# Graph attention: truncated values read by halves, two edge groups instead of three, three signs on VectorE

## Chip, cores and metric

One core of one Trainium2 chip. The metric is device microseconds for the whole program, as the median of several runs.

## What is computed

x is 2048 x 512, adj 2048 x 2048, 16 heads of 32 columns. A graph attention layer is followed by a gated feed-forward layer.

```python
seq = (x @ W_seq).reshape(N, H, DH)                       # x: the layer-normed rows
scores = leaky_relu(score1[:, :, None] + score2[:, None, :], 0.2)
attn = softmax(scores + (1.0 - adj)[None] * -65500.0, axis=-1)
hidden = einsum('hij,jhd->ihd', attn, seq).reshape(N, 512)
x = x + elu(hidden @ W_out + b_out)
x = x + ffn(layernorm(x))                                 # entmax gate, two factored products, gelu
```

## The kernel before

The exponential of a leaky score factors into a row part and a column part on each side of zero, so attention is two masked sums per head: one over the edges with a score below zero, one over those above. Per head there are 16 tiles of 128 source rows, cut in 8 groups of two. ScalarE writes the signs of a tile (VectorE those of two tiles); VectorE ands them with the edges for the mask below, and xors that with the edges for the mask above. In three of the 8 groups (the edge groups) no second mask is made: TensorE multiplies the whole edge tile by the values above and subtracts the masked part with a sign-turned copy of the values. The masks are fp8 weights; the values, three bf16 parts that add up to the fp32 value, are the moving operand. VectorE cuts three groups of the next head before it empties the 8 banks of this one into `sums`; the ring of masks holds four groups. GpSimd scales and adds the sums of an earlier head (`combine`) and weighs the values of a later one (`weigh`), which VectorE then splits in parts.

Of the kernel before, what the change touches and what calls it, by code (L numbers as in the profile page):

```python
# [32 lines left out]
def gat_ffn(nc, x, adj_t, w_seq, a1, a2, w_out, b_out, proj, c1, win1, wout1_t, c2, win2, wout2_t, out):  # L33
# [12 lines left out]
    EDGE = 8.0  # L46

# [13 lines left out]
    SIGN_ON_DVE = (1, 10)  # L61
# [4 lines left out]
    EDGE_FIRST, EDGE_STEP = 1, 3  # L66
# [4 lines left out]
    SLOTS = 2 * T + N_EDGE  # L71
# [7 lines left out]
    with ExitStack() as ctx:  # L79
        def sem(name):  # L80
            return ctx.enter_context(nc.semaphore(name))
# [41 lines left out]
        vals = [place(f"vals{i}", [P, SLOTS, PART, DV], BF16) for i in range(2)]  # L123
        weighted = place("weighted", [P, T, 2, DV])
        residue = place("residue", [P, T, 2, DV])
# [3 lines left out]
        rden = place("rden", [P, T])  # L129
        scale_n = [place(f"scale_n{i}", [P, T, 2]) for i in range(2)]  # L130

        SMALL_AT = at[0]

# [5 lines left out]
        WEIGHTED_AT = VALS_AT + 2 * -(-2 * SLOTS * SIDE // 32) * 32  # L139
        w_seq_sb = place("w_seq_sb", [P, KD, D], F32, SIGNS_AT)  # L140
        s1_t = place("s1_t", [H, N], F32, SIGNS_AT + 4 * KD * D)
        adj_stage = place("adj_stage", [P, 2, N], F32, MASKS_AT)
        wa_prod = place("wa_prod", [P, 2, KD, D], F32, S1_AT)
# [4 lines left out]
        assert at[0] <= WEIGHTED_AT  # L148
        at[0] = WEIGHTED_AT
        w_seq_hi = place("w_seq_hi", [P, KD, D], F32R)  # L150
        w_seq_lo = place("w_seq_lo", [P, KD, D], F32R)
# [9 lines left out]
        shifted = place("shifted", [P, 3, T, H])  # L161

# [155 lines left out]
        weights_ready = sem("weights_ready")  # L318

# [84 lines left out]
        def _(sp):  # L404
# [13 lines left out]
            with sp.Fori(1, T // 2) as tp:  # L418
                for i in range(2):

                    sp.wait_ge(edges_ready, 2 * tp + i - 1)
                    sp.sem_inc(sp_passed_waits)
                    sp.dma_start(adj_stage[:, i, :], adj_view[bass.ds(2 * tp + i, 1)].rearrange("a p n -> (a p) n"))\
                        .then_inc(adj_in[i], 16)
# [94 lines left out]
        def weigh(engine, h):  # L519

            wt = weight[:, :, bass.ds(h, 1), :].rearrange("p t a s -> p t (a s)")
            engine.tensor_tensor(  # L522
                weighted[:, :, :, 0:DH], seq[:, :, bass.ds(DH * h, DH)].unsqueeze(2).to_broadcast([P, T, 2, DH]),
                wt.unsqueeze(3).to_broadcast([P, T, 2, DH]), ALU.mult).then_inc(weighted_ready, 1)
            engine.tensor_copy(weighted[:, :, :, DH], wt).then_inc(weighted_ready, 1)
# [3 lines left out]
        def _(pool):  # L529
# [31 lines left out]
            def last_group_started(h):  # L561
                pool.wait_ge(bank_passed, BANKS * (GROUPS_FREE + NG * h + NG - 1) + 1)

            def weigh_ahead(h):
                pool.wait_ge(vals_ready, h)
                weigh(nc.gpsimd, h)

            pool.wait_ge(weights_ready, 4)
            pool.wait_ge(seq_ready, 2 + T)
            weigh_ahead(1)  # L570
            last_group_started(0)
            weigh_ahead(2)
            with pool.Fori(0, H // 2 - 2) as hp:
                for i in range(2):
                    last_group_started(2 * hp + i + 1)
                    combine(2 * hp + i, i)
                    weigh_ahead(2 * hp + i + 3)
            for h in range(H - 4, H - 1):
                last_group_started(h + 1)
                combine(h, h % 2)  # L580
                if h + 3 < H:
                    weigh_ahead(h + 3)
# [38 lines left out]
        def _(act):  # L621
# [13 lines left out]
            def adj_tile(tp, i):  # L635
                act.wait_ge(adj_in[i], 16 * tp + 16)
                nc.scalar.activation(edges[:, bass.ds(2 * tp + i, 1), :].rearrange("p a n -> p (a n)"), adj_stage[:, i, :],
                                     ACT.Copy, scale=EDGE).then_inc(edges_ready, 1)

# [10 lines left out]
            for q in range(C):  # L650
                if 0 < q < C - 1:
                    deviation(q + 1)
                with act.Fori(q * TPC // 2, (q + 1) * TPC // 2 - (q == C - 1)) as tp:
                    for i in range(2):
                        copy_xn_hi(2 * tp + i + 1, 1 - i)
                        evict_seq(2 * tp + i, i)
                        adj_tile(tp, i)
# [160 lines left out]
        def _(dve):  # L818
# [102 lines left out]
            SPLIT, SCALE = 4, 3  # L921

            def split_values(h, i, base):

                v = vals[i][:, 0:2 * T]
                w = weighted[:].rearrange("p t s d -> p (t s) d")
                r = residue[:].rearrange("p t s d -> p (t s) d")
                dve.wait_ge(weighted_ready, 2 * (h + 1))
                nc.vector.tensor_copy(v[:, :, 0, :], w).then_inc(dve_step, 1)
                dve.wait_ge(dve_step, base + 1)  # L930
                nc.vector.tensor_tensor(r, w, v[:, :, 0, :], ALU.subtract).then_inc(dve_step, 1)
                dve.wait_ge(dve_step, base + 2)
                nc.vector.tensor_copy(v[:, :, 1, :], r).then_inc(dve_step, 1)
                dve.wait_ge(dve_step, base + 3)
                nc.vector.tensor_tensor(v[:, :, 2, :], r, v[:, :, 1, :], ALU.subtract).then_inc(dve_step, 1)
                dve.wait_ge(dve_step, base + 4)
                over_zero = v.rearrange("p (g f) a d -> p g f (a d)", f=2 * GROUP)[:, EDGE_FIRST:NG:EDGE_STEP, 1:2 * GROUP:2, :]
                minus = vals[i][:, 2 * T:SLOTS].rearrange("p (g f) a d -> p g f (a d)", f=GROUP)
                nc.vector.tensor_scalar(minus, over_zero, -1.0, None, ALU.mult).then_inc(vals_ready, 1)

            def cut_pair(h, i, g):

                dve.wait_ge(bank_passed, BANKS * (NG * h + g + 1))
                js = range(g * GROUP, (g + 1) * GROUP)
                pair = slice(js[0], js[-1] + 1)
                ring = slice(js[0] % RING, js[-1] % RING + 1)
                for j in js:
                    if j in SIGN_ON_DVE:
                        dve.wait_ge(neg_cut, T * h + j + 1)
                        nc.vector.tensor_scalar(signs[:, j % SIGNS, :], s1_bc[i][:], neg_s2[:, j, bass.ds(h, 1)], EDGE,  # L950
                                                ALU.is_lt, ALU.mult).then_inc(signs_dve, 1)
                for j in js:
                    if j in SIGN_ON_DVE:
                        dve.wait_ge(signs_dve, N_DVE * h + up_to(SIGN_ON_DVE, j))
                dve.wait_ge(signs_act, N_ACT * h + up_to(act_tiles, js[-1]))
                nc.vector.tensor_tensor(masks[:, ring, 0, :].bitcast(I32), edges[:, pair, :].bitcast(I32),  # L956
                                        signs[:, ring, :].bitcast(I32), ALU.bitwise_and).then_inc(neg_cut, GROUP)
                if g in pos_groups:
                    dve.wait_ge(neg_cut, SIGNS + T * h + js[-1] + 1)
                    nc.vector.tensor_tensor(masks[:, ring, 1, :].bitcast(I32), edges[:, pair, :].bitcast(I32),  # L960
                                            masks[:, ring, 0, :].bitcast(I32), ALU.bitwise_xor).then_inc(pos_cut, 1)
# [26 lines left out]
            dve.wait_ge(weights_ready, 2)  # L988
            dve.wait_ge(seq_ready, 2 + T)
            weigh(nc.vector, 0)  # L990
# [313 lines left out]
        def _(pe):  # L1304
# [51 lines left out]
            def flat_slot(v, slot):  # L1356
                return v[:, slot].rearrange("p a d -> p (a d)")

            def group(h, i, g):
# [6 lines left out]
                for b in range(BANKS):  # L1366
# [4 lines left out]
                    for j in js:  # L1371
                        for q in range(Q_PER_BANK):
# [5 lines left out]
                            if g in pos_groups:  # L1378
                                mm(below, neg, flat_slot(vals[i], 2 * j), start=first, stop=last, skip_group_check=True)  # L1379
                                m = mm(above, masks[:, j % RING, 1, n].bitcast(F8), flat_slot(vals[i], 2 * j + 1), start=False,  # L1380
                                       stop=last, skip_group_check=True)
                            else:
                                minus = 2 * T + edge_tiles.index(j)
                                mm(both.rearrange("p (s c) -> p s c", s=2), neg,  # L1384
                                   vals[i][:, 2 * j:minus + 1:minus - 2 * j].rearrange("p s a d -> p s (a d)"),
                                   start=first, stop=last, skip_group_check=True)
                                m = mm(above, edges[:, j, n].bitcast(F8), flat_slot(vals[i], 2 * j + 1), start=False, stop=last,  # L1387
                                       skip_group_check=True)
# [223 lines left out]
```

## Time and profile before

| what | before |
|---|---|
| median of 3 runs | 993.76 us (991.96 to 994.79) |
| profiled execution | 991.98 us, span 990.1 us |
| TensorE matmul busy | 868.1 us (88%) |
| VectorE busy | 728.5 us (74%) |
| ScalarE busy | 596.1 us (60%) |
| GpSimd busy | 156.9 us (16%) |
| granted TensorE clock, mean | 0.944 |
| 300 to 540 us: VectorE busy, all its groups | 233 us of 240 |
| 300 to 540 us: mean of a sign on VectorE (L950) | 1283 ns |
| 300 to 540 us: mean of a subtraction in the split (L931, L935) | 1259 and 1258 ns |
| 300 to 540 us: mean of the copy with the sign turned (L939) | 474 ns |

Busy shares are means over stages with different limits. The 16 heads of attention fill about half of the span; the stretch from 300 to 540 us, used below, lies wholly inside them. PEld are the weight loads, which overlap the matmuls.

### The profile page before, as it was taken

To read this page: it belongs to the slowest core of one execution; us is meant where nothing else is said; L and a number is where in the kernel's file an instruction comes from. 1 tells how busy PE (TensorE), PEld (TensorE's weight loads), DVE (VectorE), ACT (ScalarE), POOL (GpSimd) and SP (SyncE) were. 2 spreads that over 40 slices of the span, in tenths; PEclk is the share of its full clock that TensorE was granted. 3 is DMA by queue.
4 is the path that set the end of the run, shared out by engine and by line. 5 is a ranking of instruction groups with operands and counts; after the bars stand their busy time and mean duration, and the time that the engine had idled before them with its cause. 6 is when DMAs were issued, how large, how long until landed. Compare 5 with 4: busy or idle time off the path is not lost.

```text
span 990.1 us, 25032 instructions
## 1 busy us (share of the span) xinstructions
PE 868.1 (88%) x10064; PEld 777.6 (79%) x10064; DVE 728.5 (74%) x1052; ACT 596.1 (60%) x464; POOL 156.9 (16%) x91
## 2 busy tenths in 40 slices
PE   2898489888898888988889895889898899999997
PEld 1787489888898888988889885567677678787875
DVE  6543798999999999999999995374763765464643
ACT  1567899888988889788898870265442421212120
POOL 4000111122201222022220213031111000000000
PEclk9899689999999999999999998798877999999999
DMA  7476111011110111101111012532011000000001
GB/s 298 141 247 244 55 44 45 4 44 46 44 45 3 44 46 44 45 3 44 46 44 45 3 45 60 191 128 75 32 33 43 1 1 25 18 21 21 12 32 43
DMA packets 20106, 59.56 MB, mean 60 GB/s; under 512 B 2946, under 2 KB 5602, under 8 KB 16163
## 3 DMA queue, kind: packets, MB, share of 16 engines
q1 hardware_dynamic: 20002, 57.98, 16.5%
q8 instruction: 90, 1.47, 0.6%
q14 instruction: 14, 0.11, 0.0%
HBM read 49.45 MB, written 4.33 MB: 54 GB/s over the span
## 4 chain that ended last, share of the span: by engine, by line
PE 73%; DVE 12%; issue 7%; ACT 4%; DMA 2%; DVEq 1%; ACTq 0%; SPq 0%
PE bank L1379 12%; PE bank L1380 12%; PE bank L1538 9%; PE bank L1551 9%; PE bank L1384 8%; DVE masks L956 5%; PE bank L1387 4%; PE bank L1412 4%; PE bank L1446 3%; PE bank L1322 3%; ACT signs L667 3%; PE bank L1520 2%; PE bank L1456 2%; DVE sums L968 1%; PE bank L1327 1%
## 5 line engine op out<-in xcount | busy, mean ns | idle before, releaser
L667 ACT ACTIVATE signs<-s_bc,s 128x2048 int8<-128x2048 f32 x224 | 427.6, 1989 | 60.6 <-DVE masks L956 57.4
L1379 PE MATMUL bank<-vals,masks 128*128 128x99 bf16 x2560 | 255.5, 210 | 58.4 <-DVE sums L968 42.9
L1379 PEld LDWEIGHTS bank<-vals,masks 128*128 128x128 fp8e4 x2560 | 240.1, 100 | 65.6 <-issue 61.1
L1380 PE MATMUL bank<-vals,masks 128*128 128x99 bf16 x2560 | 255.6, 212 | 0.0
L1380 PEld LDWEIGHTS bank<-vals,masks 128*128 128x128 fp8e4 x2560 | 240.8, 98 | 0.0
L1384 PE MATMUL bank<-vals,masks 128*128 128x198 bf16 x1536 | 206.9, 249 | 0.0
L1387 PE MATMUL bank<-vals,edges 128*128 128x99 bf16 x1536 | 204.8, 206 | 0.0
L956 DVE TENSOR_TENSOR masks<-edges,signs 128x1024 int32<-128x1024 int32 x128 | 180.5, 1420 | 13.7 <-DVE signs L950 4.7
L1387 PEld LDWEIGHTS bank<-vals,edges 128*128 128x128 fp8e4 x1536 | 149.0, 97 | 0.0
L1384 PEld LDWEIGHTS bank<-vals,masks 128*128 128x128 fp8e4 x1536 | 147.9, 96 | 0.3
L797 ACT ACTIVATE h_full<-bank 128x512 f32<-128x512 f32 x64 | 38.3, 598 | 139.3 <-PE bank L1538 134.5
L960 DVE TENSOR_TENSOR masks<-edges,masks 128x1024 int32<-128x1024 int32 x80 | 110.5, 1381 | 2.8
L550 POOL TENSOR_TENSOR sums<-sums,scale_n 128x1024 f32<-128x1024 f32 x15 | 36.5, 2430 | 361.9 <-PE bank L1387 361.9
L1538 PE MATMUL bank<-z_parts,wout_hi 128*128 128x512 f32 (+1 forms) x256 | 90.9, 401 | 2.1 <-DVE z_parts L1229 2.1
L1256 DVE CAST hr_hi<-h_full 128x512 fp32r<-128x512 f32 x64 | 27.3, 426 | 67.7 <-ACT h_full L797 67.7
L968 DVE TENSOR_REDUCE sums<-bank 128x132 f32<-128x396 f32 x128 | 62.6, 556 | 9.1 <-PE bank L1387 9.1
L1538 PEld LDWEIGHTS bank<-z_parts,wout_hi 128*128 128x128 f32 x256 | 48.9, 191 | 15.7 <-issue 6.0
L1551 PE MATMUL bank<-hr_hi,win_hi 128*128 128x512 f32 x128 | 49.9, 390 | 2.7 <-DVE hr_lo L1258 2.7
L1538 PE MATMUL bank<-z_parts,wout_lo 128*128 128x512 f32 (+1 forms) x128 | 50.6, 395 | 0.0
L1551 PE MATMUL bank<-hr_hi,win_lo 128*128 128x512 f32 x128 | 49.8, 389 | 0.0
L1551 PE MATMUL bank<-hr_lo,win_hi 128*128 128x512 f32 x128 | 49.8, 389 | 0.0
L522 POOL TENSOR_TENSOR weighted<-seq,weight 128x1024 f32 (+1 forms) x15 | 43.0, 2864 | 35.1 <-PE bank L1387 26.8
(192 smaller groups left out, 1269.0 us busy)
## 6 DMA issues: line engine op xcount, KB each, us to landing
adj_stage<-in_adj_dram SPq DMA_DIRECT2D x16, 1024.0 KB, 4.9
s_bc<-s_rows SPq DMA_DIRECT2D x14, 1024.0 KB, 4.9
rows<-in_x_dram SPq DMA_DIRECT2D x4, 1024.0 KB, 11.9
x<-in_x_dram SPq DMA_DIRECT2D x4, 1024.0 KB, 6.2
hq<-rows SPq DMA_DIRECT2D x16, 256.0 KB, 3.1
out_dram<-out_rows SPq DMA_DIRECT2D x16, 256.0 KB, 2.0
stage<-in_L_ffn_Win_dram SPq DMA_DIRECT2D x5, 512.0 KB, 3.5
stage<-in_L_ffn_Wout_dram SPq DMA_DIRECT2D x5, 512.0 KB, 3.4
```

Source lines behind the costliest of these rows:

```text
L522: engine.tensor_tensor(weighted[:, :, :, 0:DH], seq[:, :, bass.ds(DH * h, DH)].unsqueeze(2).to_broadcast([P, T, 2, DH]), wt.unsqueeze(3).t ...
L667: nc.scalar.activation(signs[:, j % SIGNS, :], s1_bc[i][:], ACT.Sign, bias=s12[:, j, bass.ds(H + h, 1)]).then_inc(signs_act, 1)
L956: nc.vector.tensor_tensor(masks[:, ring, 0, :].bitcast(I32), edges[:, pair, :].bitcast(I32), signs[:, ring, :].bitcast(I32), ALU.bitwise_a ...
L960: nc.vector.tensor_tensor(masks[:, ring, 1, :].bitcast(I32), edges[:, pair, :].bitcast(I32), masks[:, ring, 0, :].bitcast(I32), ALU.bitwis ...
L968: nc.vector.tensor_reduce(sums[i][:, b * Q_PER_BANK:(b + 1) * Q_PER_BANK].rearrange("p q s d -> p (q s) d"), psum[b][:, 0:2 * Q_PER_BANK * ...
L1379: mm(below, neg, flat_slot(vals[i], 2 * j), start=first, stop=last, skip_group_check=True)
L1380: m = mm(above, masks[:, j % RING, 1, n].bitcast(F8), flat_slot(vals[i], 2 * j + 1), start=False, stop=last, skip_group_check=True)
L1384: mm(both.rearrange("p (s c) -> p s c", s=2), neg, vals[i][:, 2 * j:minus + 1:minus - 2 * j].rearrange("p s a d -> p s (a d)"), start=firs ...
L1387: m = mm(above, edges[:, j, n].bitcast(F8), flat_slot(vals[i], 2 * j + 1), start=False, stop=last, skip_group_check=True)
L1412: mm(psum[2 + i][:, :], left[l][:, k, :], right[r][:, k, :], start=(k == 0 and l == r), stop=False)
L1538: m = mm(psum[1 + o % 3][:, :], left[l][:, k, o * P:(o + 1) * P], z1[s][:, k, :], start=(k == 0 and l == s), stop=(k == KR - 1 and s == 1))
L1551: m = mm(psum[4 + r][:, :], left[l][:, o, r * P:(r + 1) * P], right[s][:], start=(o == 0 and l == s), stop=(o == KO - 1 and s == 1))
```

## The change

The values are kept as fp32 words in three places: the weighed value itself, the value less its upper half, and that less its own upper half. A part is the upper 16 bits of a word, read as bf16 at a step of two; GpSimd weighs directly into the first place. The edge groups become groups 3 and 7, four tiles instead of six. Their edges are stored as -120 instead of 8, so the sign is a bit that the mask's and clears; the sign-turned copy falls away, and the weights of those tiles' values above are turned once in setup. The signs of tiles 3, 8 and 13 are VectorE's, cut one group ahead of their masks. `combine` waits for the cuts that stand ahead of the emptying, and two setup loops are unrolled.

```diff
-    SIGN_ON_DVE = (1, 10)
+    SIGN_ON_DVE = (3, 8, 13)
-    EDGE_FIRST, EDGE_STEP = 1, 3
+    EDGE_FIRST, EDGE_STEP = 3, 4
...
-        vals = [place(f"vals{i}", [P, SLOTS, PART, DV], BF16) for i in range(2)]
-        weighted = place("weighted", [P, T, 2, DV])
-        residue = place("residue", [P, T, 2, DV])
+        vals = [place(f"vals{i}", [P, T, 2, PART, DV]) for i in range(2)]
...
-            with sp.Fori(1, T // 2) as tp:
+            for tp in range(1, T // 2):
...
+        def upper_half(words):
+            return words.bitcast(BF16)[..., 1::2]
+
-        def weigh(engine, h):
+        def weigh(engine, h, i):
             wt = weight[:, :, bass.ds(h, 1), :].rearrange("p t a s -> p t (a s)")
             engine.tensor_tensor(
-                weighted[:, :, :, 0:DH], seq[:, :, bass.ds(DH * h, DH)].unsqueeze(2).to_broadcast([P, T, 2, DH]),
+                vals[i][:, :, :, 0, 0:DH], seq[:, :, bass.ds(DH * h, DH)].unsqueeze(2).to_broadcast([P, T, 2, DH]),
                 wt.unsqueeze(3).to_broadcast([P, T, 2, DH]), ALU.mult).then_inc(weighted_ready, 1)
-            engine.tensor_copy(weighted[:, :, :, DH], wt).then_inc(weighted_ready, 1)
+            engine.tensor_copy(vals[i][:, :, :, 0, DH], wt).then_inc(weighted_ready, 1)
...
-            def last_group_started(h):
-                pool.wait_ge(bank_passed, BANKS * (GROUPS_FREE + NG * h + NG - 1) + 1)
-
-            def weigh_ahead(h):
-                pool.wait_ge(vals_ready, h)
-                weigh(nc.gpsimd, h)
+            def emptying_starts(h):
+                pool.wait_ge(pos_cut, N_POS * (h + 1) + up_to(pos_groups, GROUPS_AHEAD - 1))
+
+            def weigh_ahead(h, i):
+                pool.wait_ge(bank_passed, BANKS * (GROUPS_FREE + NG * (h - 1)))
+                weigh(nc.gpsimd, h, i)
...
                 for i in range(2):
-                    last_group_started(2 * hp + i + 1)
+                    emptying_starts(2 * hp + i + 1)
                     combine(2 * hp + i, i)
-                    weigh_ahead(2 * hp + i + 3)
+                    weigh_ahead(2 * hp + i + 3, 1 - i)
...
-                                     ACT.Copy, scale=EDGE).then_inc(edges_ready, 1)
+                                     ACT.Copy, scale=MINUS_EDGE if 2 * tp + i in edge_tiles else EDGE).then_inc(edges_ready, 1)
...
-                v = vals[i][:, 0:2 * T]
-                w = weighted[:].rearrange("p t s d -> p (t s) d")
-                r = residue[:].rearrange("p t s d -> p (t s) d")
+                v = vals[i][:].rearrange("p t s a d -> p (t s) a d")
                 dve.wait_ge(weighted_ready, 2 * (h + 1))
-                nc.vector.tensor_copy(v[:, :, 0, :], w).then_inc(dve_step, 1)
+                nc.vector.tensor_tensor(v[:, :, 1, :], v[:, :, 0, :], upper_half(v[:, :, 0, :]), ALU.subtract).then_inc(dve_step, 1)
                 dve.wait_ge(dve_step, base + 1)
-                nc.vector.tensor_tensor(r, w, v[:, :, 0, :], ALU.subtract).then_inc(dve_step, 1)
-                dve.wait_ge(dve_step, base + 2)
-                nc.vector.tensor_copy(v[:, :, 1, :], r).then_inc(dve_step, 1)
-                dve.wait_ge(dve_step, base + 3)
-                nc.vector.tensor_tensor(v[:, :, 2, :], r, v[:, :, 1, :], ALU.subtract).then_inc(dve_step, 1)
-                dve.wait_ge(dve_step, base + 4)
-                over_zero = v.rearrange("p (g f) a d -> p g f (a d)", f=2 * GROUP)[:, EDGE_FIRST:NG:EDGE_STEP, 1:2 * GROUP:2, :]
-                minus = vals[i][:, 2 * T:SLOTS].rearrange("p (g f) a d -> p g f (a d)", f=GROUP)
-                nc.vector.tensor_scalar(minus, over_zero, -1.0, None, ALU.mult).then_inc(vals_ready, 1)
+                nc.vector.tensor_tensor(v[:, :, 2, :], v[:, :, 1, :], upper_half(v[:, :, 1, :]), ALU.subtract).then_inc(vals_ready, 1)
...
+                if g + 1 < NG:
+                    cut_signs(h, i, g + 1)
...
-                nc.vector.tensor_tensor(masks[:, ring, 0, :].bitcast(I32), edges[:, pair, :].bitcast(I32),
-                                        signs[:, ring, :].bitcast(I32), ALU.bitwise_and).then_inc(neg_cut, GROUP)
+                if g in edge_groups:
+                    nc.vector.scalar_tensor_tensor(out=below, in0=edge, scalar=NO_SIGN, in1=sign, op0=ALU.bitwise_and,
+                                                   op1=ALU.bitwise_and).then_inc(neg_cut, GROUP)
+                else:
+                    nc.vector.tensor_tensor(below, edge, sign, ALU.bitwise_and).then_inc(neg_cut, GROUP)
...
-                                minus = 2 * T + edge_tiles.index(j)
-                                mm(both.rearrange("p (s c) -> p s c", s=2), neg,
-                                   vals[i][:, 2 * j:minus + 1:minus - 2 * j].rearrange("p s a d -> p s (a d)"),
+                                mm(both, neg, upper_half(vals[i][:, j].rearrange("p s a d -> p (s a d)")),
                                    start=first, stop=last, skip_group_check=True)
```

## Rows read from the trace of the kernel before

**Rows 1.** Groups of instructions, 300 to 540 us: busy us, mean ns, idle before.

```profile
L1379 PE MATMUL bank<-vals,masks 128*128 128x99 bf16 x1248 | 123.9, 209 | 22.8 <-DVE sums L968 22.8
...
L956 DVE TENSOR_TENSOR masks<-edges,signs 128x1024 int32<-128x1024 int32 x61 | 85.8, 1417 | 5.2 <-DVE signs L950 2.8 <-PE bank L1387 1.4 <-PE bank L1380 0.5
```

**Rows 2.** Timeline of VectorE, 352 to 384 us: start us, us, engine, line.

```profile
355.67 4.08 DVE L956 TENSOR_TENSOR masks<-edges,signs 128x1024 int32<-128x1024 int32 x2
359.77 2.00 DVE L960 TENSOR_TENSOR masks<-edges,masks 128x1024 int32<-128x1024 int32 x1
...
374.76 1.22 DVE L956 TENSOR_TENSOR masks<-edges,signs 128x1024 int32<-128x1024 int32 x1
...
377.15 0.70 DVE L929 CAST vals<-weighted 128x1056 bf16<-128x1056 f32 x1
```

**Rows 3.** Timeline of GpSimd, 352 to 384 us.

```profile
356.18 2.48 POOL L550 TENSOR_TENSOR sums<-sums,scale_n 128x1024 f32<-128x1024 f32 x1 [23.22 <-PE bank L1387]
...
360.65 2.91 POOL L522 TENSOR_TENSOR weighted<-seq,weight 128x1024 f32 x1
```

## What the time will be

> In the attention stage VectorE sets the pace. From 300 to 540 us, 7.8 heads of about 30.9 us, it is busy 233 us of 240; TensorE waits 22.8 us for its emptying of the banks, 2.9 us at each head's start [rows 1]. So I count VectorE per head.
>
> Taken away: two casts of about 0.70 us and the sign-turned copy (0.47 us), 1.88 us in all; the two subtractions of 1.26 us stay. Signs cut a group ahead save about 0.36 us of waiting (2.8 us over 7.8 heads). Added: one more xor mask at 1.22 us and one more sign at 1.28 us. Two masks become a scalar_tensor_tensor, which I take to cost what the plain one does. The balance is +0.26 us: nothing gained [rows 1, 2].
>
> What decides is GpSimd. A mask takes 1.22 us alone, but the three from 355.67 to 361.7 us, beside GpSimd's scaling and adding (2.48 and 1.85 us), take about 2.0 us each: 2.4 us lost per head, which agrees with the mean of 1417 ns [rows 1, 2, 3]. The change lets GpSimd start these only when VectorE empties banks, 4 us of reading PSUM, beside which the weighing runs now. The weighing (2.91 us and a short copy) moves behind and reaches about 2 us into the next masks, which gives 0.8 us back. So -1.6 + 0.2 = -1.4 us per head, 22 us over 16 [rows 3].
>
> TensorE loses about 1 us of columns per head and ScalarE one sign of 2 us; neither binds. The unrolled setup loops I take as even.
>
> Strongest way to the other side: the weighing slows the masks as much as the scaling did, the 0.26 us per head remain, and the kernel takes 998 us. Far worse, but unlikely, would be a slower read of values at a step of two by TensorE, whose slack is only the 2.9 us.
>
> I predict 972 us, between 956 and 988; chances 0.84 faster, 0.05 within 0.3%, 0.11 slower.

## The result, and the profile after

The changed kernel takes 959.56 us (median of 4 runs, 954.27 to 961.46) beside 993.14 us of the kernel before on the same chip: a ratio of 0.9652, interval 0.961 to 0.9694, or 33.6 us less. The profiled executions took 961.46 and 991.98 us, 30.5 us apart.

| what | before | after |
|---|---|---|
| TensorE matmul busy | 868.1 us (88%) | 861.9 us (90%) |
| VectorE busy | 728.5 us (74%) | 717.1 us (75%) |
| ScalarE busy | 596.1 us (60%) | 563.9 us (59%) |
| GpSimd busy | 156.9 us (16%) | 128.8 us (13%) |
| granted TensorE clock, mean | 0.944 | 0.940 |
| first reduction out of the banks starts at | 143.8 us | 142.1 us |
| last one starts at | 608.6 us | 585.8 us |
| from there to the end of the span | 381.5 us | 373.7 us |

So of 30.6 us in the spans, 1.7 came before the first reduction, 21.1 from there to the last, and 7.8 behind it, where the change alters no computation. The 21.1 us are 25.4 us gained up to the emptying of head 14 and 4.3 us lost in the last head: from that emptying to the last one the kernel before takes 25.3 us, the changed kernel 29.6 us.

The groups of instructions of the changed kernel, 300 to 540 us (busy us, mean ns, idle before), which answer to [rows 1]:

```profile
L1385 PE MATMUL bank<-vals,masks 128*128 128x99 bf16 x1562 | 156.9, 212 | 11.4 <-DVE sums L971 11.4
...
L963 DVE TENSOR_TENSOR masks<-edges,masks 128x1024 int32<-128x1024 int32 x51 | 62.5, 1225 | 1.7
L960 DVE TENSOR_TENSOR masks<-edges,signs 128x1024 int32<-128x1024 int32 x50 | 61.0, 1219 | 0.0
...
L957 DVE SCALAR_TENSOR_TENSOR masks<-edges,signs 128x1024 int32<-128x1024 int32 x16 | 19.5, 1219 | 0.0
L552 POOL TENSOR_TENSOR sums<-sums,scale_n 128x1024 f32<-128x1024 f32 x8 | 15.3, 1914 | 191.9 <-DVE masks L963 191.9
L524 POOL TENSOR_TENSOR vals<-seq,weight 128x1024 f32 x7 | 13.5, 1935 | 0.0
...
L977 DVE TENSOR_TENSOR den<-sums,row_scale 128x32 f32<-128x32 f32 x8 | 10.0, 1256 | 1.2
```

The masks' means fell from 1417 and 1384 to 1219 and 1225 ns: in this stretch every mask now takes what one takes alone. GpSimd's own steps are shorter too (the scaling 1914 ns, 2499 before). On VectorE the one thing that became much longer is a multiplication of 32 elements (L977), 1256 ns where it took 209.

The timeline of the changed kernel around one emptying, VectorE and then GpSimd (start us, us), which answers to [rows 2, 3]:

```profile
374.33 1.22 DVE L960 TENSOR_TENSOR masks<-edges,signs 128x1024 int32<-128x1024 int32 x1
375.59 1.23 DVE L963 TENSOR_TENSOR masks<-edges,masks 128x1024 int32<-128x1024 int32 x1
376.73 3.90 DVE L971 TENSOR_REDUCE sums<-bank 128x132 f32<-128x396 f32 x8
380.78 1.24 DVE L977 TENSOR_TENSOR den<-sums,row_scale 128x32 f32<-128x32 f32 x1
...
376.89 1.91 POOL L552 TENSOR_TENSOR sums<-sums,scale_n 128x1024 f32<-128x1024 f32 x1 [23.99 <-DVE masks L963]
378.99 1.10 POOL L555 TENSOR_TENSOR rows<-sums 128x512 f32 x1 [0.18 <-POOL sums L552]
380.04 1.94 POOL L524 TENSOR_TENSOR vals<-seq,weight 128x1024 f32 x1
```

The scaling and adding now lie under the eight reductions of the banks, 3.90 us as before, and neither slows the other. The weighing then meets the 32-element multiplication, which ends at 382.02 us, as the weighing does (381.98).

The last head is another matter. GpSimd no longer waits for that head's last group, and cuts the low parts of the output weights beside VectorE's last masks:

```profile
563.56 3.28 DVE L963 TENSOR_TENSOR masks<-edges,masks 128x1024 int32<-128x1024 int32 x1
566.76 3.38 DVE L940 TENSOR_SCALAR signs<-s_bc,neg_s 128x2048 int8<-128x2048 f32 x1
...
562.40 6.66 POOL L560 TENSOR_TENSOR w_out_lo<-stage,w_out_hi 128x1024 fp32r<-128x1024 f32 x2
```

Four masks and a sign take 14.0 us there instead of 6.2 us, and TensorE is busy 3.2 of the 6 us from 570 to 576 us.

### The profile page after: what moved, and what is told of

It is laid out like the page before. It is cut to its first block, busy times and chain, and to the rows that moved or that the text cites. A ratio compares the mean times of both kernels' runs of the same rounds, so it can differ in the third digit from the quotient of the medians.

```text
span 959.5 us, 24900 instructions
## 1 busy us (share of the span) xinstructions
PE 861.9 (90%) x10064; PEld 777.1 (81%) x10064; DVE 717.1 (75%) x1037; ACT 563.9 (59%) x448; POOL 128.8 (13%) x91
## 4 chain that ended last, share of the span: by engine, by line
PE 76%; DVE 13%; issue 5%; ACT 5%; DMA 1%; DVEq 1%; ACTq 0%; SPq 0%
PE bank L1386 14%; PE bank L1385 14%; PE bank L1542 9%; PE bank L1555 9%; PE bank L1389 6%; PE bank L1416 4%; PE bank L1328 3%; PE bank L1391 3%; PE bank L1450 3%; DVE sums L971 3%; ACT signs L671 3%; PE bank L1524 3%; DVE masks L960 2%; PE bank L1460 1%; PE bank L1333 1%
## 5 line engine op out<-in xcount | busy, mean ns | idle before, releaser
L671 ACT ACTIVATE signs<-s_bc,s 128x2048 int8<-128x2048 f32 x208 | 395.6, 1988 | 68.0 <-DVE masks L957 65.1
L1385 PE MATMUL bank<-vals,masks 128*128 128x99 bf16 x3072 | 311.7, 213 | 40.8 <-DVE sums L971 23.8
L1385 PEld LDWEIGHTS bank<-vals,masks 128*128 128x128 fp8e4 x3072 | 302.8, 102 | 42.5 <-issue 42.5
L1386 PE MATMUL bank<-vals,masks 128*128 128x99 bf16 x3072 | 311.8, 215 | 0.0
L1386 PEld LDWEIGHTS bank<-vals,masks 128*128 128x128 fp8e4 x3072 | 302.2, 99 | 0.0
L1389 PE MATMUL bank<-vals,masks 128*128 128x198 bf16 x1024 | 142.8, 250 | 0.0
L1391 PE MATMUL bank<-vals,edges 128*128 128x99 bf16 x1024 | 141.5, 208 | 0.0
L963 DVE TENSOR_TENSOR masks<-edges,masks 128x1024 int32<-128x1024 int32 x96 | 121.2, 1263 | 3.3
L960 DVE TENSOR_TENSOR masks<-edges,signs 128x1024 int32<-128x1024 int32 x96 | 119.1, 1240 | 4.7 <-ACT signs L671 4.3
L1389 PEld LDWEIGHTS bank<-vals,masks 128*128 128x128 fp8e4 x1024 | 98.9, 97 | 0.0
L1391 PEld LDWEIGHTS bank<-vals,edges 128*128 128x128 fp8e4 x1024 | 98.3, 96 | 0.0
L552 POOL TENSOR_TENSOR sums<-sums,scale_n 128x1024 f32<-128x1024 f32 x15 | 29.7, 1979 | 343.8 <-DVE masks L963 342.1
L940 DVE TENSOR_SCALAR signs<-s_bc,neg_s 128x2048 int8<-128x2048 f32 x48 | 63.7, 1327 | 7.6 <-PE bank L1386 6.1
```

The lines of the kernel that those rows point to most:

```text
L671: nc.scalar.activation(signs[:, j % SIGNS, :], s1_bc[i][:], ACT.Sign, bias=s12[:, j, bass.ds(H + h, 1)]).then_inc(signs_act, 1)
L960: nc.vector.tensor_tensor(below, edge, sign, ALU.bitwise_and).then_inc(neg_cut, GROUP)
L1385: mm(below, neg, side(i, j, 0), start=first, stop=last, skip_group_check=True)
L1386: m = mm(above, masks[:, j % RING, 1, n].bitcast(F8), side(i, j, 1), start=False, stop=last, skip_group_check=True)
L1389: mm(both, neg, upper_half(vals[i][:, j].rearrange("p s a d -> p (s a d)")), start=first, stop=last, skip_group_check=True)
L1391: m = mm(above, edges[:, j, n].bitcast(F8), side(i, j, 1), start=False, stop=last, skip_group_check=True)
```

## Experiments

The first three undo or make alone the new moment at which GpSimd starts `combine`; the kernel before took 992.8 us (median of 7 runs) beside all four.

**The changed kernel, `combine` started as before.**

```diff
-            def emptying_starts(h):
-                pool.wait_ge(pos_cut, N_POS * (h + 1) + up_to(pos_groups, GROUPS_AHEAD - 1))
+            def last_group_started(h):
+                pool.wait_ge(bank_passed, BANKS * (GROUPS_FREE + NG * h + NG - 1) + 1)
...
-                    emptying_starts(2 * hp + i + 1)
+                    last_group_started(2 * hp + i + 1)
...
-                if h + 2 < H:
-                    emptying_starts(h + 1)
+                last_group_started(h + 1)
```

> The changed kernel with one thing undone: GpSimd starts the scaling and adding of a head when TensorE has passed the first bank of the next head's last group, as before the change (for head 14 too). Theory (GpSimd slowing VectorE's masks is the cost that the change took away, 1.4 us per head, and a late last combine costs 7.6 us after attention): masks of about 2.0 us return, three per head, and the time goes up by 14 x 1.4 + 7.6 = 27 us, to about 987 us. Rival (the gain comes from less work on VectorE, the split by halves, and fewer columns on TensorE): the time stays at 958 to 964 us.

Measured: 979.65 us, ratio to the kernel before 0.9869 (0.9842 to 0.9896), so 20.1 us of the gain are gone and about 13 us stay. The groups from 300 to 540 us of this kernel (busy us, mean ns):

```profile
L962 DVE TENSOR_TENSOR masks<-edges,masks 128x1024 int32<-128x1024 int32 x48 | 68.3, 1423 | 1.6
L959 DVE TENSOR_TENSOR masks<-edges,signs 128x1024 int32<-128x1024 int32 x48 | 65.4, 1362 | 0.0
...
L552 POOL TENSOR_TENSOR sums<-sums,scale_n 128x1024 f32<-128x1024 f32 x8 | 20.2, 2522 | 185.3 <-PE bank L1390 185.3
...
L976 DVE TENSOR_TENSOR den<-sums,row_scale 128x32 f32<-128x32 f32 x8 | 1.7, 210 | 1.2
```

The slow masks are back, and the 32-element multiplication is quick again. The theory holds in kind and the rival falls; the 27 us expected were 7 too many. By these means the masks lose 16.4 us over 8 heads against 1219 and 1225 ns, 2.05 us per head and not 2.4; with the 1.05 us of the 32-element multiplication back, over 14 heads, and the 6.6 us that the last `combine` measures below, that makes 20.6 us.

**The kernel before, `combine` of heads 0 to 13 started as after.**

```diff
+            def emptying_starts(h):
+                pool.wait_ge(pos_cut, N_POS * (h + 1) + up_to(pos_groups, GROUPS_AHEAD - 1))
...
-                    last_group_started(2 * hp + i + 1)
+                    emptying_starts(2 * hp + i + 1)
...
-                last_group_started(h + 1)
+                (emptying_starts if h + 2 < H else last_group_started)(h + 1)
```

> The kernel before with one thing changed: for heads 0 to 13 the scaling and adding waits until VectorE has made all cuts that stand ahead of the emptying; the last one (head 14) stays as it was. Theory (GpSimd's contention): the three slow masks go back to 1.22 us, a 32-element multiplication behind the emptying takes about 1.2 us instead of 0.2, so 14 x 1.4 = 20 us less, about 973 us. Rival (less work on VectorE and TensorE is the gain): 993 us, no change.

Measured: 975.1 us (6 runs, 968.06 to 977.93), ratio 0.9827 (0.98 to 0.9855): 17.7 us less from one wait, with all of the work unchanged. The groups from 300 to 540 us of this kernel:

```profile
L959 DVE TENSOR_TENSOR masks<-edges,signs 128x1024 int32<-128x1024 int32 x65 | 78.6, 1220 | 5.0 <-DVE signs L953 3.2 <-PE bank L1390 0.5 <-PE bank L1383 0.5
L963 DVE TENSOR_TENSOR masks<-edges,masks 128x1024 int32<-128x1024 int32 x40 | 49.0, 1225 | 1.4
...
L977 DVE TENSOR_TENSOR den<-sums,row_scale 128x32 f32<-128x32 f32 x8 | 10.2, 1277 | 1.1
```

**The kernel before, only the last `combine` freed.**

```diff
             for h in range(H - 4, H - 1):
-                last_group_started(h + 1)
+                if h + 2 < H:
+                    last_group_started(h + 1)
```

> The kernel before with one thing changed: the combine of head 14 no longer waits for the last group of head 15, so GpSimd's low parts of the output weights and the loads behind them come earlier. Theory (the tail: a late last combine slows VectorE's last steps by 3.6 us and puts the rows of x ahead of the hidden rows in the DMA queues, 4 us): 7.6 us less, about 985.5 us. Rival (the tail follows from the attention stage as a whole, not from this wait): 993 us.

Measured: 986.2 us, ratio 0.9925 (0.99 to 0.9949), 6.6 us less. The timeline of the kernel before, 600 to 627 us, VectorE, GpSimd and the DMA issues (SPq):

```profile
609.25 1.21 DVE L974 TENSOR_TENSOR den<-sums,row_scale 128x32 f32<-128x32 f32 x1
...
611.01 1.75 DVE L980 TENSOR_TENSOR scale_n<-row_scale,rden 128x32 f32<-128x32 f32 x1
612.79 2.22 DVE L1020 TENSOR_TENSOR sums<-sums,scale_n 128x1024 f32<-128x1024 f32 x1
...
608.07 4.64 POOL L558 TENSOR_TENSOR w_out_lo<-stage,w_out_hi 128x1024 fp32r<-128x1024 f32 x2
612.67 1.25 POOL L558 TENSOR_TENSOR b_lo<-stage,b_hi 1x512 fp32r<-1x512 f32 x1
...
613.24 0.93 SPq L472 DMA_DIRECT2D x<-in_x_dram  x2
615.77 1.19 SPq L479 DMA_DIRECT2D hq<-rows  x2
```

and of the experiment:

```profile
612.93 0.21 DVE L975 TENSOR_TENSOR den<-sums,row_scale 128x32 f32<-128x32 f32 x1
...
613.68 0.19 DVE L981 TENSOR_TENSOR scale_n<-row_scale,rden 128x32 f32<-128x32 f32 x1
613.91 1.22 DVE L1021 TENSOR_TENSOR sums<-sums,scale_n 128x1024 f32<-128x1024 f32 x1
...
605.51 0.93 SPq L472 DMA_DIRECT2D x<-in_x_dram  x2
615.89 1.19 SPq L479 DMA_DIRECT2D hq<-rows  x2
```

In the kernel before, GpSimd's low parts of the output weights and of their bias, behind a late `combine`, run beside VectorE's last small steps and its last scaling, and the two transfers of x (1024 KB each) are issued 2.5 us ahead of the first hidden rows, which TensorE starts on 6.9 us after their issue (at 622.7 us). With the last `combine` freed the scaling is quick, x is issued 10.4 us ahead, and TensorE starts 2.4 us after the issue (at 618.3 us). That the loads of x hold up the hidden rows is read from this order; no run moves the loads alone.

**The changed kernel, three edge groups again.**

```diff
-    EDGE_FIRST, EDGE_STEP = 3, 4
+    EDGE_FIRST, EDGE_STEP = 1, 3
```

> The changed kernel with groups 1, 4 and 7 as edge groups again instead of 3 and 7: one xor mask of 1.2 us less on VectorE per head, and 32 more matmul pairs of 0.136 instead of 0.095 us, 1.3 us more, on TensorE per head. If VectorE alone sets the pace after the change: 16 x 1.2 = 19 us less, about 940 us. If TensorE, now at about 27.0 us of a head of 29.2 us and with about 1 us at each head's start that it can't avoid, binds as soon as VectorE loses work: 956 to 964 us, no change. I expect the second, and that the choice of edge groups gave the change nothing.

Measured: 974.09 us, ratio to the kernel before 0.9796 (0.9768 to 0.9824): 14.5 us slower than the changed kernel, where neither reading expected a loss. Its emptyings start 28.26 and 32.5 us apart by turns (28.85 and 29.3 in most heads of the changed kernel). The waits of this kernel, 300 to 540 us (who waited for whom: us in total, times, longest):

```profile
PE bank L1385 <- DVE sums L971: 11.9, 4, 3.1
DVE signs L940 <- PE bank L1391: 11.3, 8, 2.5
DVE masks L960 <- PE bank L1386: 4.8, 4, 1.2
```

and its stretches at the start of a long head (busy us of each engine, then the granted clock, PEclk, third from the end):

```profile
348.00:351.00 3.00, 3.00 (x51) 3.00 (x49) 2.38 (x3) 3.00 (x3) 0.00 (x0) 1.00 0.00 0
351.00:354.00 3.00, 1.90 (x28) 1.70 (x26) 3.00 (x7) 3.00 (x2) 2.43 (x2) 1.00 0.02 5
354.00:357.00 3.00, 1.32 (x28) 1.35 (x29) 2.78 (x6) 2.31 (x2) 2.66 (x3) 1.00 0.02 5
357.00:360.00 3.00, 3.00 (x41) 3.00 (x39) 2.44 (x4) 0.00 (x0) 0.00 (x0) 0.51 0.00 0
360.00:363.00 3.00, 3.00 (x45) 2.97 (x43) 2.56 (x3) 2.67 (x2) 0.00 (x0) 0.93 0.02 5
```

The short heads are VectorE's: one mask less makes them 0.6 us shorter, and VectorE waits 0.6 us for a sign of ScalarE in them. In the long ones TensorE has waited 2.8 us for the banks, its granted clock falls to 0.51, and VectorE, which with fewer masks depends on TensorE sooner, waits for it. So with one mask less on VectorE and more matmuls on TensorE, TensorE does bind, and that costs more than the mask saves.

## Why the prediction was right, and where it was short

Forecast were 972 us, between 956 and 988, a gain of 22 us; measured were 959.56 us, a gain of 33.6 us, near the lower end of the range.

**Main cause: GpSimd's scaling and adding no longer runs beside VectorE's masks.** The prediction named it, and it is shown. In the old kernel, with no work changed, GpSimd was made to start the scaling and adding of heads 0 to 13 only when VectorE has cut the masks that stand ahead of the emptying: the time fell by 17.7 us (992.8 to 975.1). With the old moment put back in the new kernel, for the last head too, 20.1 us of the gain were lost (979.65 us). Before, three masks per head took about 2.0 us instead of 1.2; after, all of them take 1.22 us from 300 to 540 us. The moment is now when VectorE reduces banks in PSUM, and there GpSimd slows nothing: the eight reductions take 3.90 us, as they did. Beside the masks the two engines seem to take turns: three masks alone (1.22 us each) and GpSimd's two steps alone (1.91 and 1.10 us) add up to 6.7 us, and the three masks took 6.03 us.

The Trainium skill says in GPSIMD Engine Reference, section Key points, that GpSimd shares its SBUF interfaces with VectorE and contends with VectorE instructions that have two SBUF inputs or run in a two-port performance mode. The traces agree on the first: two-input operations slowed (masks from 1.22 to 2.0 us, a 32-element multiplication from 0.21 to 1.25 us), and reductions out of PSUM did not. A sign, which has one large input, slowed too, from 1.28 to 3.38 us in the changed kernel's last head; no run shows in which mode it ran.

**The give-back was near in size and wrong in place.** The weighing of a later head's values, which follows the scaling and adding on GpSimd, was expected to run 2 us into the next masks and cost 0.8 us per head. It took 1.93 us instead of 2.91, ended before the masks, and cost 1.05 us on the 32-element multiplication. The loss before was 2.4 us per head (three masks in 6.03 us, 3.6 us after), so the traces give 1.4 net, where 1.6 had been predicted; alone it measured 17.7 / 14 = 1.26. The prediction counted 16 heads; only 14 have this scaling and adding beside masks, as head 14's comes behind the last mask and head 15's is VectorE's.

**The step that failed: the tail was not looked at.** The old order let GpSimd's last scaling, of head 14, wait for the last group of head 15. Behind it GpSimd cut the output weights and their bias while VectorE did its own last steps (a scaling of 2.22 instead of 1.22 us, and a small step of 1.75 us), and the loads of x went out 2.5 us ahead of the first hidden rows. Freeing that one wait in the old kernel gave 6.6 us (986.2 us). With it the forecast gain of 22 us would have been about 28. The freed work is not free: it now runs beside the masks of head 15, and in the changed kernel's profile the last head is 4.3 us longer (29.6 instead of 25.3 us) while the stretch behind the last emptying is 7.8 us shorter.

**The balance of work was mis-sized.** The work taken from VectorE and added to it was put at +0.26 us per head, a small loss. A head in which VectorE waits for no other engine takes 28.91 us in the old kernel with the wait moved and 28.85 us in the changed kernel, so it is about -0.06 us. The split of the values shrank from 4.46 to 2.46 us from start to the next step, the step from a sign on VectorE to its mask from 1.48 to 1.20 us, twice per head, and one mask and one sign more cost 1.2 to 1.3 us each, since an operation starts before the one ahead has quite ended. Over 16 heads that is about 5 us less than the sum had.

**A rest is not explained.** By medians, what the two waits do not explain is 33.6 - 17.7 - 6.6 = about 9 us, and 13 us stayed when both were undone in the new kernel. The profile of that run (span 976.3 us, 13.8 less than before) has 4.5 us of it ahead of the first emptying, 10.7 us from there to the last, and 1.3 us lost behind it. The unrolled setup loops, which the prediction took as even, lie in the first stretch: the three old kernels reach the first emptying at 143.6 to 143.9 us, the three new ones at 139.3 to 142.1 us. Of the 10.7 us about 4 are masks that by their means lose 2.05 us per head there and 2.34 in the kernel before, and 1 is the balance of work. The others are not placed, and the parts (unrolled loops, values by halves, signs, edge groups) were not separated.

**That TensorE does not bind held only just.** Fewer edge groups, those in which TensorE multiplies the whole edge tile, were to take 1 us off it per head, and a slower read of the values at a step of two was called unlikely. But a pair of matmuls over 99 and 198 columns went from 0.131 to 0.136 us, and a pair over twice 99 from 0.092 to 0.095, both at the full granted clock, now that the values are read at a step of two. The three kernels with the old values all have the first pace and the three with the new ones the second; no run changes the step alone. With 160 and 96 pairs before and 192 and 64 after, TensorE has 160 x 0.092 + 96 x 0.131 = 27.3 and 192 x 0.095 + 64 x 0.136 = 26.9 us per head: almost nothing was saved. What the fewer edge groups did, by these sums, was to make room for that slower read: with three edge groups in the new kernel TensorE would need 160 x 0.095 + 96 x 0.136 = 28.3 us, and the time was 974.09 us, 14.5 us more.

## What to carry to other kernels

Before counting instructions, compare an operation's mean duration with the shortest one in its group: a mask of 1.42 us beside one of 1.22 told of contention that moving a single wait removed. Try GpSimd's elementwise work where VectorE reads PSUM, not where it has two operands in SBUF, and look also at what the last round of a loop leaves to run into the next stage, and at what work that is set free earlier then runs beside. When two engines are both nearly full in a stage (TensorE 95% and VectorE 96% here), work taken off one of them must be priced by what the other then does, its clock included.

## What the runs showed of the hardware that was not expected

A moving operand of bf16 read at a step of two elements cost 3 to 4% of a matmul's pace (0.136 beside 0.131 us for 297 columns, 0.095 beside 0.092 for 198). The Trainium skill, in SBUF — State Buffer in the section Door 1: The DMA port swizzle, has strides free for bf16 as long as accesses stay within a line of 16 bytes twice or more. By that the step of two would have cost nothing; the traces show a small cost.

A wait of TensorE of the same length did and did not lower its clock. In the changed kernel TensorE waited 2.8 us at the start of the head at 347 us and the clock fell to 0.52, about the lower of its two levels, 1.2 GHz (busy us of TensorE, weight loads, VectorE, ScalarE and GpSimd, then the granted clock, third from the end):

```profile
344.00:347.00 3.00, 3.00 (x48) 3.00 (x46) 2.97 (x3) 3.00 (x3) 0.00 (x0) 1.00 0.00 0
347.00:350.00 3.00, 0.28 (x5) 0.09 (x2) 3.00 (x7) 3.00 (x3) 2.19 (x2) 0.91 0.02 5
350.00:353.00 3.00, 2.95 (x37) 2.98 (x38) 2.80 (x5) 1.96 (x2) 2.90 (x3) 0.52 0.03 5
353.00:356.00 3.00, 3.00 (x68) 3.00 (x66) 2.42 (x4) 0.00 (x0) 0.00 (x0) 1.00 0.03 5
```

In the kernel before it waited 3.1 us near 361 us, and the clock stayed at 1.00:

```profile
359.00:361.00 2.00, 0.76 (x12) 0.57 (x10) 1.97 (x2) 2.00 (x2) 2.00 (x2) 1.00 0.05 8
361.00:363.00 2.00, 0.12 (x3) 0.15 (x4) 2.00 (x4) 2.00 (x2) 2.00 (x1) 1.00 0.00 0
```

Why the one wait lowered it and the other did not stays open. In the changed kernel the next head then starts without such a wait, so heads of 29.3 and 28.85 us alternate; with three edge groups the same alternation costs 4 us in every second head.
